# Expert loops over unpadded sorted rows: (tile, expert) parts instead of padded tiles

### What is the reference?

```python
# f0
logits = flat @ Wr
weights = softmax(top_vals); top1 = top_idx[:, 0]
h = gelu(einsum('td,edh->teh', flat, W1)); y = einsum('teh,ehd->ted', h, W2)
out = weights[:, 0][:, None] * y[top1]
...
# f1 (f3 the same with relu and its own router)
h = gelu(einsum('bsd,edh->bseh', x, w1) + b1)
expert_out = einsum('bseh,ehd->bsed', h, w2) + b2
sel = take_along_axis(expert_out, top_i[..., None], axis=2)
out = (top_p[..., None] * sel).sum(axis=2)
```

### Which lines change?

The sorted rows are packed without a gap, so there are exactly 32 or 64 tiles; the border between two experts may lie inside a tile. The unit of the matmul work is now a part, one tile with one expert: a tile has as many parts as experts reach into it, and there are 32+7 = 39 or 64+7 = 71 parts. For each part TensorE and ScalarE do all 128 rows of the tile. VectorE multiplies the gate column with the part's mask of rows (`part_gate`) and adds the part's result, times that, into the tile's entry in a ring of 16 results (`y`), which is cleared beforehand. Gathers and scatters are one a tile. The gather ring has 20 buffers in place of 4, and the first 20 gathers come ahead of the first scatter. The scatter of tile t waits until part t+7 is added. Transposes are done four tiles at a time into four PSUM banks that hold 16 tiles; ScalarE picks the slot of a part by a register. In `route` the index chain behind the one-hot matmuls becomes 2 steps (f0) or 5 (f1, f3), since no slot is empty; the tile, the expert and the mask of each part come from two transposes, a comparison and a matmul placed between the groups of one-hots. `d_y` is read back in one DMA a quarter for both choices.

```diff
 BIG = 3.0e38
 NE = 8
-RING = 4
-YROWS = 2 * T + 80 * P
+YROWS = 2 * T
+SEG_RING = 16
+CODE0 = 63
...
 
-        self.tiles = choices * NT + NE - 1
-        self.cols = -(-self.tiles // RING) * RING
+        self.packed = choices * NT
+        self.parts = self.packed + NE - 1
 
 
...
+    N, W = m.parts, 32
+    ROWS_OF = m.choices * NT
+    SHIFT = 17 if m.choices == 2 else 18
     lg = m.lg
+    m.cols = m.packed
     m.second = sb("second", [P, m.cols])
-    m.src = sb("src", [P, m.cols], I32)
     m.dst = sb("dst", [P, m.cols], I32)
-    m.expert = sb("expert", [1, m.cols], I32)
+    m.src = sb("src", [P, m.cols], I32) if m.choices == 2 else m.dst
+    m.expert, m.code = sb("expert", [1, N], I32), sb("code", [1, N], I32)
+    m.mine = sb("mine", [P, N])
     with ExitStack() as tmp:
         def tb(name, shape, dt=F32):
             return tmp.enter_context(nc.sbuf_tensor(f"{tag}_{name}", shape, dt))
...
-                start, n_e, tiles_e, cumt, base = [small[:, i, :] for i in range(5)]
-                step(TT(n_e, cum[:, :, NT - 1], exc[:, :, 0], ALU.subtract))
-                step(TS(smalli[:], n_e, float(P - 1), None, ALU.add))
-                step(TS(smalli[:], smalli[:], 7, None, ALU.arith_shift_right))
-                step(nc.vector.tensor_copy(tiles_e, smalli[:]))
-                step(nc.vector.tensor_tensor_scan(cumt, ones_r[:, 0:NE], tiles_e, 0.0, ALU.mult, ALU.add))
-                step(TT(base, cumt, tiles_e, ALU.subtract))
-                step(TS(base, base, float(P), None, ALU.mult))
-                step(TT(base, base, exc[:, :, 0], ALU.subtract))
-                step(TT(exc[:], exc[:], bc(base, (P, NE, NT), 2), ALU.add))
+                first, n_e, cut, off = exc[:, :, 0], small[:, 0], small[:, 1], small[:, 2]
+                first_i, rest_i, tile_i = [smalli[:, i] for i in range(3)]
+
+                def rows(block, lo=0):
+                    return part_rows[:, 1, block * W + lo:block * W + NE]
+                dve.wait_ge(tables, 5)
+                TT(n_e, cum[:, :, NT - 1], first, ALU.subtract).then_inc(steps, 1)
+                TS(first_i, first, 0.0, None, ALU.add).then_inc(steps, 1)
+                step.n += 2
+                dve.wait_ge(steps, step.n)
+                TS(rest_i, first_i, P - 1, None, ALU.bitwise_and).then_inc(steps, 1)
+                TS(tile_i, first_i, 7, None, ALU.arith_shift_right).then_inc(steps, 1)
+                step.n += 2
+                dve.wait_ge(steps, step.n)
+                step(TS(cut, rest_i, 0.0, None, ALU.is_gt))
+                step(nc.vector.tensor_tensor_scan(off, ones_r[:, 0:NE], cut, 0.0, ALU.mult, ALU.add))
+                STT = nc.vector.scalar_tensor_tensor
+                TT(part_rows[:, 0].rearrange("p (b w) -> p b w", w=W)[:, :, 0:NE], bc(tile_i, (P, P // W, NE), 1),
+                   bc(off, (P, P // W, NE), 1), ALU.add).then_inc(rows_made, 1)
+                STT(out=rows(1, 1), in0=cut[:, 1:], scalar=float(P), in1=n_e[:, 0:NE - 1], op0=ALU.mult, op1=ALU.add).then_inc(rows_made, 1)
+                STT(out=rows(2), in0=cut, scalar=float(P), in1=n_e, op0=ALU.mult, op1=ALU.add).then_inc(rows_made, 1)
+                nc.vector.tensor_copy(rows(3), cut).then_inc(rows_made, 1)
...
+                def begin_parts():
+                    dve.wait_ge(rows_turned, 2)
+                    late_step(nc.vector.tensor_copy(part_cols[:].rearrange("p a b -> p (a b)"), k.bank[7][:, 0:2 * P]))
+                    TS(begun[:], k.part_no[:, :, 0:N], part_cols[:, 0, 0:1], None, ALU.is_ge).then_inc(parts_begun, 1)
+
+                def finish_parts():
+                    dve.wait_ge(parts_found, 1)
+                    expert, upto, off_at, from_ = [k.bank[7][:, b * N:(b + 1) * N] for b in (0, 2, 3, 1)]
+                    TT(m.mine[:], k.slot_at[:, 0:N], from_, ALU.is_ge).then_inc(late, 1)
+                    TT(below[:], k.slot_at[:, 0:N], upto, ALU.is_lt).then_inc(late, 1)
+                    TT(tile_f[:], k.iota_f[0:1, 0:N], off_at[0:1], ALU.subtract).then_inc(late, 1)
+                    late_step.n += 3
+                    dve.wait_ge(late, late_step.n)
+                    TT(m.mine[:], m.mine[:], below[:], ALU.mult).then_inc(late, 1)
+                    TS(tile_no[:, 0], tile_f[:], float(m.packed - 1), None, ALU.min).then_inc(late, 1)
+                    late_step.n += 2
+                    dve.wait_ge(late, late_step.n)
+                    late_step(TS(tile_no[:, 1], tile_no[:, 0], SEG_RING - 1, None, ALU.bitwise_and))
+                    TT(m.code[:], expert[0:1], tile_no[:, 1], ALU.add)
+                    nc.vector.tensor_copy(m.expert[:], expert[0:1])
                 for g in range(NG):
                     js = slice(g * GR, (g + 1) * GR)
                     wait(dve, one_used, g - 1)
...
                     TT(ohr[:, g % 2], row_of[:], bc(fri[:, js], (P, P, GR), 1), ALU.is_equal).then_inc(tile_hot, 1)
                     dve.wait_ge(tile_hot, 2 * g + 2)
                     TT(ohi[:, g % 2], picked[:, g % 2], bc(tokv[:, js], (P, m.cols, GR), 1), ALU.mult).then_inc(oh, 1)
-                step = Steps(dve, late)
-                step(TT(cmp_[0:1], bc(k.iota_f[0:1, 0:m.cols], (1, m.cols, NE), 2), bc(cumt[0:1], (1, m.cols, NE), 1), ALU.is_ge))
-                step(RED(ef[0:1], cmp_[0:1], AX.X, ALU.add))
-                step(TS(m.expert[:], ef[0:1, :], float(NE - 1), None, ALU.min))
-                step(TS(padrow[:], k.iota_f[:, 0:m.cols], float(P), k.pcol[:, 1:2], ALU.mult, ALU.add))
-                step(nc.vector.tensor_copy(padsrc[:], k.pcol[:, 2:3]))
-
-                dve.wait_ge(one_used, NG)
-                step(nc.vector.tensor_copy(jj[:], k.bank[1][:, 0:m.cols]))
-                step(TS(ti[:], jj[:].bitcast(I32), 16, None, ALU.arith_shift_right))
-                step(TS(f1[:], ti[:], 0.0, None, ALU.is_equal))
-                step(TS(ti[:], ti[:], -float(NOTOKEN), 0.0, ALU.add, ALU.max))
-                step(TS(part_i[:], ti[:], P - 1, None, ALU.bitwise_and))
-                step(TS(tile_i[:], ti[:], 7, None, ALU.arith_shift_right))
-                step(TS(ti[:], tile_i[:], NT - 1, None, ALU.bitwise_and))
-                step(TS(m.second[:], tile_i[:], float(NT), None, ALU.is_ge))
-                step(nc.vector.scalar_tensor_tensor(out=pp[:], in0=part_i[:], scalar=float(2 * NT), in1=tile_i[:], op0=ALU.mult, op1=ALU.add))
-                step(TT(jj[:], padrow[:], f1[:], ALU.mult))
-                step(TT(m.dst[:], jj[:], pp[:], ALU.add))
-                step(nc.vector.scalar_tensor_tensor(out=pp[:], in0=part_i[:], scalar=float(NT), in1=ti[:], op0=ALU.mult, op1=ALU.add))
-                step(TS(f1[:], f1[:], padsrc[:], None, ALU.mult))
-                step(TT(m.src[:], pp[:], f1[:], ALU.add))
+                    if g == TURN:
+                        begin_parts()
+                    if g == FINISH:
+                        finish_parts()
                 if m.b1 is not None:
                     dve.wait_ge(b1_turned, 1)
-                    step(nc.vector.tensor_copy(m.b1[:], k.bank[7][:, 0:NE * HS]))
+                    late_step(nc.vector.tensor_copy(m.b1[:], k.bank[0][:, 0:NE * HS]))
+                dve.wait_ge(one_used, NG)
+                late_step(TS(ti[:], k.bank[1][:, 0:m.cols].bitcast(I32), SHIFT, None, ALU.arith_shift_right))
+                TS(m.dst[:], ti[:], -float(CODE0 * ROWS_OF), None, ALU.add).then_inc(late, 1)
+                late_step.n += 1
+                if m.choices == 2:
+                    late_step(TS(choice_i[:], ti[:], 1, None, ALU.bitwise_and))
+                    TS(m.src[:], m.dst[:], 1, None, ALU.arith_shift_right)
+                    TS(m.second[:], choice_i[:], 0.0, None, ALU.add)
...
+                pe.wait_ge(tables, 5)
+                pe.wait_ge(rows_made, 4)
+                for i in range(2):
+                    nc.tensor.transpose(k.bank[7][:, i * P:(i + 1) * P], part_rows[:, i, :], k.ident[:]).then_inc(rows_turned, 1)
...
+                    if g == TURN + 1:
+                        pe.wait_ge(parts_begun, 1)
+                        nc.tensor.matmul(k.bank[7][:, 0:4 * N], part_cols[:, 1, :], flat(begun[:]), start=True, stop=True).then_inc(parts_found, 1)
+                    if g == NG - 2 and m.b1 is not None:
+                        pe.wait_ge(wl, 16 * len(weights))
+                        nc.tensor.transpose(k.bank[0][:, 0:NE * HS], m.b1_rows[:], k.ident[0:NE * HS, 0:NE * HS]).then_inc(b1_turned, 1)
...
-    N = m.tiles
-    RX, RT, AHEAD = 4, 4, 6
-    I = m.cols // RX
-    LAST = N - (I - 1) * RX
-    BT, BH, BY = (k.bank[0], k.bank[1]), (k.bank[2], k.bank[3]), (k.bank[4], k.bank[5])
+    M, N = m.packed, m.parts
+    RX, RY, RT = 20, SEG_RING, 4
+    LATE = NE - 1
+    BH, BY = (k.bank[4], k.bank[5]), (k.bank[6], k.bank[7])
     with ExitStack() as st:
         def sb(name, shape, dt=F32):
             return st.enter_context(nc.sbuf_tensor(f"{tag}_{name}", shape, dt))
         xs = sb("xs", [P, RX, GROW])
```

(249 more changed lines are left out.)

101 lines of the change are left out of this document (38 added, 63 removed).

### What did one profiled run look like?

How to read it: one execution, slowest core, us unless ns; L and a number is a source line. 1 busy time by engine, 2 the same in 40 slices (tenths; PEclk the granted TensorE clock), 3 DMA queues, 4 the chain that set the end, 5 groups by cost and what they waited for, 6 DMA issues and landing times. The chain is left out here.

```text
span 1497.7 us, 28585 instructions
## 1 busy us (share of the span) xinstructions
PE 1153.8 (77%) x8571; PEld 874.0 (58%) x8571; DVE 867.2 (58%) x2348; ACT 606.4 (40%) x1153; POOL 810.2 (54%) x908
## 2 busy tenths in 40 slices
PE   3539955894579999646775999996999985699993
PEld 2428843683368877535443665554788742688882
DVE  4661235466755655588884652337799825555554
ACT  2115526342335555334321333213554452355551
POOL 7227756465317777552444888863444210377773
PEclk9669987898769999878897999998999987699997
DMA  4041227000321121301304555542000005111115
GB/s 120 2 179 49 53 86 120 4 0 1 110 95 51 53 53 53 120 29 34 83 1 113 106 99 104 106 69 64 1 0 0 0 8 183 26 54 53 53 53 188
DMA packets 87403, 96.47 MB, mean 64 GB/s; under 512 B 19509, under 2 KB 66742, under 8 KB 86774
## 3 DMA queue, kind: packets, MB, share of 16 engines
q1 hardware_dynamic: 61430, 54.59, 12.5%
q0 software_dynamic: 22848, 32.85, 10.3%
q10 hardware_dynamic: 3008, 7.57, 1.3%
HBM read 65.71 MB, written 29.26 MB: 63 GB/s over the span
## 5 line engine op out<-in xcount | busy, mean ns | idle before, releaser
L1081 POOL DMA_INDIRECT f_xs<-d_xn,f_src x181 | 175.6, 970 | 140.0 <-POOLq L863 85.8
L1085 POOL DMA_INDIRECT d_y<-f_y,f_dst x181 | 178.7, 987 | 76.5 <-issue 51.4
L1117 PE MATMUL psum<-f_xsT,f_w1e 128*128 128x128 f32 x1448 | 210.8, 290 | 8.5 <-ACT f_xsT L1157 2.5
L1125 PE MATMUL psum<-f_w,f_hT 128*128 x1448 | 207.1, 287 | 0.3 <-ACT f_hT L1167 0.3
L1117 PEld LDWEIGHTS psum<-f_xsT,f_w1e 128*128 128x128 f32 x1448 | 183.1, 198 | 34.3 <-issue 30.0
L1125 PEld LDWEIGHTS psum<-f_w,f_hT 128*128 128x128 f32 x1448 | 176.7, 193 | 9.5 <-issue 0.7
L571 PE MATMUL psum<-ident,xn 128*128 128x128 f32 x256 | 48.9, 371 | 134.3 <-DVE xn L544 134.2
L1202 DVE TENSOR_TENSOR f_hpre<-psum,f_b 128x512 f32<-128x512 f32 x142 | 98.2, 691 | 72.4 <-PE psum L1117 69.5
L1152 ACT COPY f_w1e<-f_w 128x512 f32 x181 | 111.8, 618 | 54.2 <-PEq L863 29.2
L571 PEld LDWEIGHTS psum<-ident,xn 128*128 128x128 f32 x256 | 41.9, 194 | 141.5 <-ACT xn L585 136.1
L2426 POOL DMA_INDIRECT d_acc<-f_y,f_token x64 | 101.9, 1593 | 33.2 <-issue 17.7
(11 more groups left out here) (464 smaller groups left out, 2356.9 us busy)
## 6 DMA issues: line engine op xcount, KB each, us to landing
f_w<-d_y SPq DMA_DIRECT2D x20, 512.0 KB, 6.6
d_xn<-xn ACTq DMA_DIRECT2D x3, 2080.0 KB, 11.4
f_w<-in_L_ffn_W SPq DMA_DIRECT2D x2, 2048.0 KB, 8.5
a_v<-in_ctx SPq DMA_DIRECT2D x4, 1024.0 KB, 9.5
f_wg<-in_WgT SPq DMA_DIRECT2D x16, 256.0 KB, 2.8
f_wu<-in_WuT SPq DMA_DIRECT2D x16, 256.0 KB, 3.2
f_wd<-in_WdT SPq DMA_DIRECT2D x16, 256.0 KB, 4.1
f_xs<-d_xn,f_src POOLq DMA_INDIRECT x181, 2.6
```

The costliest lines, as they stand in the source:

```text
L1081: nc.gpsimd.indirect_dma_start(xs[:, u % RX, :], None, k.d_xn, bass.IndirectOffsetOnAxis(m.src[:, n:n + 1], 0)).then_inc(gathered[u % RX], 16)
L1085: nc.gpsimd.indirect_dma_start(k.d_y, bass.IndirectOffsetOnAxis(m.dst[:, n:n + 1], 0), y[:, u % RT, :], None).then_inc(scattered[u % RT], 16)
L1117: last = nc.tensor.matmul(BH[u % 2][:, s * P:(s + 1) * P], w1e[:, u % RT, s * P:(s + 1) * P], xsT[:, u % RT, :], start=True, stop=True)
L1125: last = nc.tensor.matmul(BY[u % 2][:, 0:D], hT[:, u % RT, s, :], m.w2[:, bass.ds(e * FF + s * D, D)], start=s == 0, stop=s == HS - 1)
```

### How fast was the old version?

| | |
|---|---|
| median of the runs | 1499.47 us (1498.87 to 1499.84) |
| span of the profiled execution | 1497.7 us |
| TensorE busy | 1153.8 us (77%) |
| VectorE busy | 867.2 us (58%) |
| ScalarE busy | 606.4 us (40%) |
| GpSimd busy | 810.2 us (54%) |
| DMA mean | 64 GB/s |

### What was predicted before the run?

The prediction took GpSimd's queue of gathers and scatters to bound the expert loops. 45 us saved in the loops and 4 us in routing make 49 us, giving 1450 us, between 1432 and 1478, with faster at 0.88.

### Faster or slower?

New time over old: 0.9744, so faster.

The changed kernel takes 1463.38 us (median of 4 runs, 1461.85 to 1466.74), the kernel before 1499.65 us beside it. The ratio is 0.9744 (95% interval 0.9719 to 0.9768): 2.6% faster.

The account below looks back on a forecast made before the run.

Parts of the forecast that it names:

- The pace of GpSimd: Three expert loops: GpSimd's queue sets the pace, a gather and scatter pair taking 2.57 us, waiting for nothing but issue.
- The reordered loop: f1 and f3: 20 gathers 25 us, 44 pairs 113, about 14 parts 31, landing and last steps 5; 174 us, 15 less.
- 5 us for last steps: End of each expert loop: about 5 us for landing and last steps, behind the parts for which nothing is gathered.
- 89 us forecast: f0 loop: 25 us gathers, 31 pairs, 28 parts without biases at 2.0 each, 5 last steps; 15 us less.
- the 45 forecast: Three expert loops together: 45 us saved, 15 us in each of f0, f1 and f3.
- VectorE's pace, 2.2 us a part: Loop tails with biases: 2.2 us a part, for a clear, a masked gate and an addition reading and writing SBUF.
- The danger that the prediction named: Biased loops: VectorE becomes the bound past 2.6 us a part; at 2.9, program about 1515 us; slower given 0.08.
- Routing, 1.5 us a stage: Routing before the first gather: 4 to 5 us go, about 3 of part tables come; 1.5 us saved a stage, 4 in all.
- the forecast gain (49 us): Whole kernel: 45 us from the three loops and 4 from routing, giving 1450 us.

### Why was the prediction right, and which of its terms were off?

**The main cause.** The kernel is faster because the queue of GpSimd, which set the pace of the three expert loops, has 14 indirect transfers fewer in each loop and, with deeper rings, runs with fewer gaps at the loops' start and end. With seven gathers and seven scatters added back to every loop of the changed kernel it took 1509.7 us instead of 1463.4, and the loops f0, f1, f3 grew from 85.0, 177.8, 177.8 to 100.3, 192.6, 192.2 us: 44.5 us, more than the whole gain. With the old kernel's padded tiles kept and only its rings made as deep (20 gather buffers, 16 result buffers) it took 1481.8 us, its loops 98.2, 180.3 and 180.4 us.

The runs split the gain of the loops in three steps, each a difference of first-gather-to-last-scatter times:

| step | f0 | f1 | f3 | sum |
|---|---|---|---|---|
| old loops | 103.6 | 189.4 | 189.1 | |
| deeper rings | -5.4 | -9.1 | -8.7 | -23.2 |
| parts, masks, late scatters, with as many transfers | +2.1 | +12.3 | +11.8 | +26.2 |
| 14 transfers fewer | -15.3 | -14.8 | -14.4 | -44.5 |
| changed loops | 85.0 | 177.8 | 177.8 | -41.5 |

The size of a step may depend on the order in which they are taken; the split was measured in this order only.

**The pace of GpSimd: right.** The prediction took 2 x 1.28 us a pair, waiting for nothing but issue. The old kernel with deep rings has 142 transfers in 180.4 us, 141 intervals of 1.28 us. In the changed kernel too, GpSimd goes from the first scatter to the last gather of each loop without a gap (in f3 85 intervals in 109.7 us, 1.29 us each). The Trainium skill, "DMA: Bandwidth & Descriptors", section "SWDGE vs HWDGE vs iDMA", says that the descriptors of transfers issued from GpSimd are written by software there; the trace agrees as far as it can show this, since GpSimd is busy 0.97 to 0.99 us with each. Landing is another matter: the scatters land 2.3 us after issue (median):
```profile
d_y<-f_y,f_dst POOLq DMA_INDIRECT x160, 2.3
```
The Trainium skill, "DMA: Bandwidth & Descriptors", section "Anatomy of one DMA — SWDGE (gpsimd) path", gives about 2.0 us fixed plus bytes over 436e9 per second, as an estimate 2.15 us for these 64 KB. The trace agrees within 0.15 us. With the deep rings the landing no longer showed as a gap in GpSimd's queue; the 0.97 us on the engine and the 0.30 us of issue stayed.

**The reordered loop, 174 us forecast for f1 and f3: right in kind, 3.8 us short.** The prediction had gathers, then pairs at GpSimd's pace, then a tail at VectorE's. What it missed is the idle time between the gathers and the first scatter. That scatter waits for part 8 and not for part 1. In f3 VectorE began the addition of part 1 at 17.7 us behind the first gather and that of part 8 at 33.3 us, and the scatter started at 34.0 us: GpSimd idled 7.90 us. Its waits in f3 (us in total, times, longest):
```profile
POOL d_y L1138 <- DVE f_y L1279: 20.5, 18, 7.9
```
So the last gather came at 143.6 us, not 138; from there to the last scatter it took 34.2 us instead of the 36 forecast. That near hit is luck in part: 16 parts were left, at 2.1 us each, and the last scatter came 0.8 us behind the last addition, where the prediction had 14 parts at 2.2 and 5 us for last steps. **f0: 89 us forecast, 85.0 measured**; the last gather stood at 55.4 us (56 forecast), and the end took 29.6 us in place of 33. That the three loops together gave 41.5 us for the 45 forecast is luck too: f0 gave 18.6 instead of 15, f1 and f3 11.6 and 11.3 instead of 15 each.

**VectorE's pace, 2.2 us a part: near, 2.27 measured, and this is the limit that now stands beside GpSimd's.** The danger that the prediction named, VectorE's chain with register reads past 2.6 us a part, didn't come about, but the chain is long enough to bind: the 71 additions of f3 start between 17.7 and 177.0 us of the 177.8, 2.28 us apart in the mean, so VectorE is at work on parts nearly all the time. That fits with the 14 transfers returning 14.8 and 14.4 us there and not the 17.9 that they take on GpSimd. One period of the chain that ended last, in f3 of the changed kernel, its longer pieces (start us, us, what):
```profile
1340.47 0.33 DVE f_y L1279
1340.84 0.19 DVEq L1097
1341.08 0.05 issue
1341.15 0.05 issue
1341.27 0.10 DVEq L1239
1341.42 0.06 DVE f_hpre L1239
...
1342.39 0.21 DVE f_y_sum L1272
1342.63 0.06 DVEq L1279
1342.74 0.33 DVE f_y L1279
```
The chain passes from one addition (L1279) to the next through VectorE's own work and its queue's register instructions (DVEq); between the addition's end and the bias addition VectorE idles 0.54 us. With those reads, and the addresses made from them, replaced by fixed slots the period was 1.78 us, f1 and f3 took 169.6 and 169.7 us and the kernel 1446.8 us. Of the 8.1 us that f3 lost, 3.0 lie before the first scatter (31.0 us in place of 34.0) and 5.0 behind the last gather (29.2 in place of 34.2). The 12 us that the part form costs in each biased loop with as many transfers lie in the same two places: with the seven pairs added back GpSimd idled 8 us before the first scatter (7.9 and 8.1) and had its other waits for VectorE behind the last gather, while with the old tiles and deep rings it idled in neither. How the 12 us divide between register work and the scatter that waits for part t+7 was not tried: the fixed slots were measured without the seven pairs. In f0, without biases, VectorE waits for TensorE before nearly every addition (38 of 39), and the fixed slots changed nothing (84.9 us).

**Routing, 1.5 us a stage: near in sum (5.1 us for 4), by other shares.** First step of routing to first gather went from 25.1 to 22.5 us in f0 and from 34.4 to 31.3 in f3, but from 36.1 to 36.7 in f1. There VectorE ended its steps at 415.4 us, and the loop began at 421.8: TensorE's preparation of the next attention, queued behind the one-hot matmuls, was still running then, and ScalarE's work on its result ended last, at 420.8:
```profile
414.20 5.78 PE L324 MATMUL psum<-a_wvo,ctxT 128*128 128x128 f32 x32
```
The shorter chain was off the critical path there.

**The step that the prediction left out** is one line far from the loops: the queue of SyncE waits for ctxT to land before the first block may end. The block ended at 19.1 us instead of 12.4. With that wait alone removed from the changed kernel the kernel took 1454.9 us, its ratio to the kernel before 0.9691 instead of 0.9744. The prediction put this term at nothing. These 6.7 us are the largest part of the 12.7 between the forecast gain (49 us) and that of the medians (36.3). The end behind the last scatter took 25.3 us against 23.2, but it took 25.5 with the old kernel's code and deep rings too, so it isn't laid to the change.

### What carries over to other kernels?

Where an engine's queue issues one costly transfer after another, count them: each saved one returned 1.03 to 1.09 us of its 1.28 here (44.5 us for 42). Try deeper rings alone first: they returned 23.2 us of the loops without any change of the work. Then cost what replaces them on the next engine with its register reads included, as 0.5 us a part of them made VectorE the second limit. Where a first store waits for more than its own tile, count the idle time before it: it was 7.9 us here. And read every wait of a diff, those in the first block too: here one for data that TensorE first used 12 us later held VectorE at the end of the block for some 7 us.

### What did the runs show of the hardware?

Register instructions are not in an engine's busy time, and they still set its pace: VectorE counted 108.1 us busy of 177.8 in f3, yet taking its register reads and register addresses away shortened the loop by 8.1 us although its busy time did not fall (111.4 us).

Issuing an indirect transfer of 128 rows keeps GpSimd's queue for 1.28 us (0.97 to 0.99 us busy and 0.30 us until the next), whether gather or scatter: 142 of them stood back to back in 180.4 us, although each lands only 2.3 us (scatter) or 2.6 us (gather) after issue.
